# A late fourth part of Wq, an earlier key store, and first lo parts on VectorE in a gated cross-attention kernel

**Trace summary.** One profiled execution on the slowest core, in us unless ns is written; L12 is line 12 of the kernel. 1 busy time (PEld: TensorE's weight loads), 2 busy tenths in 40 slices (PEclk: granted clock), 3 DMA queues, 4 the chain that ended last, 5 costly groups with the idle time before them and its releaser, 6 DMA issues.

```text
span 972.2 us, 19543 instructions
## 1 busy us (share of the span) xinstructions
PE 956.6 (98%) x7056; PEld 841.4 (87%) x7056; DVE 651.1 (67%) x1197; ACT 311.9 (32%) x563; POOL 260.5 (27%) x240
## 2 busy tenths in 40 slices
PE   8899999999999999999999999999999999999998
PEld 8788888888888888888886689999999999999998
DVE  6577797887877978879777995444444545544543
ACT  5344353453544534535445631101011011100100
POOL 3353443533534435335336830000000000000000
PEclk9999999999999999999999999999999999999999
DMA  8743553634635536346367721211111111111111
GB/s 323 229 143 122 178 165 110 193 106 142 195 118 174 167 112 190 108 141 195 116 206 239 259 101 66 65 65 65 65 65 65 65 57 35 59 43 65 65 44 44
DMA packets 88736, 120.70 MB, mean 124 GB/s; under 512 B 9344, under 2 KB 70272, under 8 KB 86912
## 3 DMA queue, kind: packets, MB, share of 16 engines
q1 hardware_dynamic: 85936, 119.60, 38.9%
q10 hardware_dynamic: 2768, 0.67, 0.3%
HBM read 81.96 MB, written 37.75 MB: 123 GB/s over the span
## 4 chain that ended last, share of the span: by engine, by line
PE 91%; DVE 3%; DMA 2%; ACT 1%; ACTq 1%; issue 1%; POOL 1%; SPq 0%; POOLq 0%; DVEq 0%
PE sc L805 17%; PE pj L689 16%; PE pj L937 14%; PE kvb L937 7%; PE sc L756 6%; PE pvb L787 6%; PE tb L774 6%; PE kvb L659 4%; PE kvb L655 4%; PE pvb L791 3%; PE pj L978 2%; PE tb L921 1%; PE pj L675 1%; DMA Qstack<-mT 1%; PE sc L764 1%; DVE negmax L1239 1%
## 5 line engine op out<-in xcount | busy, mean ns | idle before, releaser
L554 POOL TENSOR_TENSOR psum_k<-probT 128x512 f32<-128x512 f32 x128 | 166.9, 1307 | 267.2 <-ACT probT L1024 267.2
L1239 DVE TENSOR_REDUCE negmax<-sc 128x2 f32<-128x512 f32 x256 | 164.7, 685 | 57.0 <-PE sc L756 55.7
L689 PE MATMUL pj<-xnT,W_hi 128*128 128x256 f32 x960 | 176.0, 282 | 0.0
L1024 ACT ACTIVATE probT<-tb 128x512 f32<-128x512 f32 x256 | 139.1, 595 | 68.7 <-PE tb L774 68.6
L805 PE MATMUL sc<-W_hi,yhl 128*128 128x512 f32 x480 | 154.7, 398 | 0.2 <-POOL yhl L588 0.2
L689 PEld LDWEIGHTS pj<-xnT,W_hi 128*128 128x128 f32 x960 | 148.0, 189 | 1.2
L689 PE MATMUL pj<-xnT,W_lo 128*128 128x256 f32 x480 | 134.5, 280 | 0.0
L937 PE MATMUL pj<-Wb_hi,x2T 128*128 128x386 f32 x512 | 134.0, 342 | 0.0
L1259 DVE RECIPROCAL rsum<-pvb 128x256 f32<-128x256 f32 x64 | 112.3, 1755 | 15.5 <-PE pvb L791 15.5
L805 PEld LDWEIGHTS sc<-W_hi,yhl 128*128 128x128 f32 x480 | 90.0, 188 | 22.3 <-POOL yhl L588 0.6
L618 POOL TENSOR_TENSOR veps<-mv,eps 128x1 f32<-128x1 f32 x16 | 5.3, 330 | 351.3 <-DVE mv L1381 351.3
(11 more groups left out here) (148 smaller groups left out, 1537.8 us busy)
## 6 DMA issues: line engine op xcount, KB each, us to landing
Qstack<-q_scratch SPq DMA_DIRECT2D x192, 128.0 KB, 2.7
q_scratch<-Qhl SPq DMA_DIRECT2D x64, 256.0 KB, 2.1
xb<-x SPq DMA_DIRECT2D x16, 512.0 KB, 5.3
ctxb_raw<-ctxT SPq DMA_DIRECT2D x16, 512.0 KB, 5.5
yT_scratch<-y_sb SPq DMA_DIRECT2D x64, 128.0 KB, 1.7
yraw<-yT_scratch SPq DMA_DIRECT2D x16, 512.0 KB, 4.9
x<-x SPq DMA_DIRECT2D x16, 512.0 KB, 3.4
out<-x SPq DMA_DIRECT2D x15, 512.0 KB, 2.6
```

What stands on the lines that cost most here:

```text
L554: nc.gpsimd.tensor_tensor(psum_k[:, g, :], probT[:, s % 2, 0, g, :], probT[:, s % 2, 1, g, :], ALU.add).then_inc(pk_ok, 1)
L689: last = nc.tensor.matmul(pj[m % 2][:, 0:T], wq_tile(w, k, m), xnT[:, h, k, :], start=k == 0 and w == HI and h == HI, stop=k == KC - 1 and ...
L1024: nc.scalar.activation(probT[:, s % 2, kc, 2 * pair:2 * pair + 2, :].rearrange("p g t -> p (g t)"), tb[f % 2][:], ACT.Exp, scale=SCALE).th ...
L1239: nc.vector.tensor_reduce(negmax[:, s % 2, qc, 2 * pair:2 * pair + 2], sc[f % 2][:].rearrange("p (g k) -> p g k", g=2), axis=AX.X, op=ALU.max,
```

**Timings so far.**

| | before |
|---|---|
| median of 3 runs | 975.4 us |
| the profiled execution's own time | 974.0 us |
| its span | 972.2 us |
| TensorE matmul busy | 956.6 us (98%) |
| VectorE busy | 651.1 us (67%) |
| ScalarE busy | 311.9 us (32%) |
| GpSimd busy | 260.5 us (27%) |
| TensorE's share of the chain that ended last | 91% |

**Reference program.**

```python
def xattn(query, key, value):                 # 8 batches, 256 tokens, 1024 wide
    Q = query @ Wq + bq                       # 32 heads of 32
    K = key @ Wk + bk                         # 8 key heads, each for 4 query heads
    V = value @ Wv + bv
    scores = einsum('bhgqd,bhkd->bhgqk', Q, K) / sqrt(32)
    y = einsum('bhgqk,bhkd->bhgqd', softmax(scores), V)
    return y @ Wo + bo
x = x + tanh(g_xattn) * xattn(layernorm(x), ctx, ctx)
x = x + tanh(g_ffn) * ffn(layernorm(x))       # gate, top 2 of 8 experts, rank 16 LoRA on one base matrix
```

**Patch.** SyncE: the store of the first keys goes ahead of the first query loads, and their load ahead of query 1's; the load of Wq's fourth quarter moves from the preamble to unit 0, behind query 4's store, and the loads of the next context's first half and of the next x, which follow in the program, now stand behind both. ScalarE and GpSimd make that quarter's hi and lo parts at the end of unit 0 instead of before it. The lo part of the second half of Wq's first quarter moves from GpSimd to VectorE. ScalarE makes the hi part of Wq's third quarter before that of Wv. In the last batch VectorE makes a lo part of Wo before a query's lo part instead of after it.

```diff
 SyncE, preamble
             queries_out(0, 1)
+            keys_out(0, 0)
             queries_in(0, 0)
-            keys_out(0, 0)
+            keys_in(0, 0)
             queries_in(0, 1)
-            keys_in(0, 0)
...
             keys_out(0, 1)
-            load_w1(wq, 3, wq_ld)
             queries_in(0, 2)
 SyncE, batch
                     if s == 0 and not last:
+                        if first:
+                            for q in q_made(b, s, last):
+                                queries_out(*q)
+                            load_w1(wq, 3, wq_ld)
                         sp.wait_ge(ctx_used, b + 1)
                         load_ctx(b + 1, 0)
...
-                    for q in q_made(b, s, last):
-                        queries_out(*q)
+                    if not (first and s == 0):
+                        for q in q_made(b, s, last):
+                            queries_out(*q)
 GpSimd, preamble
-            pool.wait_ge(wqhi_ok[0], 2)
-            nc.gpsimd.tensor_tensor(W1[LO][:, 0, :, P:], W1[RAW][:, 0, :, P:], W1[HI][:, 0, :, P:].bitcast(F32),
-                                    ALU.subtract).then_inc(wqlo_1b, 1)
             pool.wait_ge(wkvhi_ok[1], 1)
             nc.gpsimd.tensor_tensor(Wkv[LO][:, 1], Wkv[RAW][:, 1], Wkv[HI][:, 1].bitcast(F32), ALU.subtract).then_inc(wkvlo_ok[1], 1)
-            w1_lo(3)
 GpSimd, batch
                     if s < 2 and not last:
                         ctx_lo(b + 1, s)
+                    if first and s == 0:
+                        w1_lo(3)
 ScalarE, preamble
             k_hi(0, 0)
+            w1_hi(wq_ld, 2, wqhi_ok[2])
             wkv_hi(1)
-            w1_hi(wq_ld, 2, wqhi_ok[2])
...
             maxima_in(0, 0)
-            w1_hi(wq_ld, 3, wqhi_ok[3])
 ScalarE, batch
                     if s < 2 and not last:
                         ctx_hi(b + 1, s)
+                    if first and s == 0:
+                        w1_hi(wq_ld, 3, wqhi_ok[3])
 VectorE, preamble
             to_lo(wqhi_ok[0], 1, [w[:, 0, :, 0:P] for w in W1], wqlo_ok[0])
+            to_lo(wqhi_ok[0], 2, [w[:, 0, :, P:] for w in W1], wqlo_1b)
             for h in range(2):
                 ctx_lo(0, h)
 VectorE, batch
+                    if last and s < NKV - 1:
+                        for n in WO_DVE[s]:
+                            wo_lo(n)
                     if last:
                         for q in q_made(b, s, last):
                             q_lo(*q)
-                    if last and s < NKV - 1:
-                        for n in WO_DVE[s]:
-                            wo_lo(n)
```

**Outcome.** The edit hardly moved the run time (-0.39%).

The kernel takes 972.25 us (median of 12 runs, 971.49 to 973.49) against 975.9 us before (12 runs, 973.11 to 979.34): ratio 0.9961, 95% interval 0.9951 to 0.9972, about 3.7 us less. The forecast was 972.8 us. The traced run after is of 973.49 us (span 971.7 us), its slowest; the traced run before was of 974.0 us (span 972.2 us), 1.9 us under that kernel's median. So the two traces stand only 0.5 us apart, and part of the 3.7 us can't be seen in them.

The account below looks back on a forecast made before the run. TensorE, busy 98% of the span, was taken as the bound. Of 6.1 us in reach (969.3 us), a late query 6 and its new wait left about 2 us of lead there; forecast 972.8 us, range 969 to 977.

Parts of the forecast that it names:

- up to 6.1 us were in reach: Between 10 and 70 us: two TensorE waits, 2.6 and 1.1 us, plus 2.4 us of low clock; would give 969.3 us.
- the fourth quarter's lo part would be ready at about 57.3 us: Wq's late load leaving at about 43 us, plus 9.75 us to its hi part and 4.53 us on GpSimd.
- a new wait stands in front of query 6 and the low clock with it: Ahead of query 6, a wait with its lower clock takes the old one's place; lead about 2 us, not 6.
- ScalarE's queue would hold the next exponentials behind the late hi part: End of unit 0: ScalarE's in-order queue holds unit 1's exponentials behind Wq's late fourth-quarter hi part; no size given.
- a lead of 2 us at query 6 is kept: Query 6, after the lo part ready at about 57.3 us, can begin about 2 us earlier than before.
- The step that failed: First lo parts moved between VectorE and GpSimd: mostly free time lost between the engines, nothing counted beyond the keys' wait.
- the 1.1 us put down for the keys: TensorE's 1.1 us wait for the stacked keys, in reach because the key store is sent earlier.

Follow-up runs that it names:

- two further traces with the old start: The unedited kernel before, traced again (976.18 us), and the kernel before with only the last batch's new order (975.73 us).

**Why the prediction was right in its time and wrong in where the gain comes from.**

The forecast was 972.8 us, the kernel takes 972.25 us. The main cause of the gain is not the late load of Wq's fourth quarter: with every part of the change but the late load the kernel took 970.17 us, 5.6 us under the 975.79 us measured beside it, and with the late load alone 977.75 us, 2.0 us over, with an interval that just touches no change. What wins is the keys' store and load ahead of the query loads (3.2 us, from 973.35 to 970.17 us, timed in two sessions) and the lo and hi parts in their new places, together with the last batch's order (2.0 us, from 975.36 to 973.35 us); the late load gives back 2.1 us of it (from 970.17 to 972.25 us).

- That up to 6.1 us were in reach (2.6 us of wait for the maxima row, 1.1 us for the stacked keys, 2.4 us of low clock): near in size. V of batch 0 is written 6.3 us earlier than in the trace before, but 2.3 us of that stand at the first scores already (30.72 against 33.00 us), twice what was put down for the keys.
- That the fourth quarter's lo part would be ready at about 57.3 us, from a load at 43, 9.75 us to its hi part and 4.53 us on GpSimd: right within 0.6 us. The load left at 42.69, the lo part began at 53.26 and took 4.58 us, and query 6 began at 57.89 us. The path was another, though: the hi part was ready at 52.7 us, and GpSimd came to it only behind the next context's lo part (50.95 to 53.31 us), which the forecast named and left out of its sum.
- That a new wait stands in front of query 6 and the low clock with it: right that they come, wrong in place. TensorE waited 3.5 us for the next context's lo part, ahead of matmuls 4.5 us before query 6 (53.36 against 57.89 us), and 0.9 us at query 6; the clock of 47 to 62 us fell to 0.77.
- That ScalarE's queue would hold the next exponentials behind the late hi part: right, though no row read beforehand showed it. They began at 53.09 us, after that part; the scores for them were done at 49.86 us.
- That a lead of 2 us at query 6 is kept: too large for these two traces. It was 1.5 us (59.36 to 57.89), and only 0.2 us of it stood at V of batch 1; from query 6 to 62 us the granted clock was 0.56 after the change, and 1.00 before.
- **The step that failed**: "The first lo parts moved between VectorE and GpSimd mostly free time that the two engines lose to each other; I count nothing for them beyond the keys' wait", and with it the 1.1 us put down for the keys. These parts are the gain: 2.0 us for the lo and hi parts, 3.2 us for the keys. The lo and hi parts alone leave the first scores where they were (32.99 us), but let the fourth quarter's load leave 2.2 us earlier in its old place (32.11 against 34.34 us), so that the wait for the maxima row is 2.0 us and the clock of 47 to 62 us 0.93, against 2.6 us and 0.84. With the earlier keys as well the first scores begin at 31.39 us, the wait is 1.6 us and the clock stays at the upper level (1.00). The late load, from which the forecast took the removal of that wait, puts 3.5 and 0.9 us of wait in its place.

That a wrong sum met the time is in part luck: two errors stood against each other, the gain of the first parts put too low and the late load taken to win more than it loses. And the trace before that it was read from was a good run of that kernel. In two further traces with the old start a cast of 8 elements per partition on VectorE took 4.18 and 3.89 us where it takes 0.17 us by itself, because it came just behind the start of GpSimd's lo part of the fourth quarter, and V of batch 1 was written at 116.28 and 117.41 us, not at 115.81. In these three traces the maxima row held TensorE up where the fourth quarter landed at 42.1 us, and the cast where it landed at 40.3 and 41.0 us.

Of the 3.7 us between the medians the traced pair shows 0.5 us. The other traces show two places where the rest can lie. One is the later V of batch 1 just named, up to 1.6 us. The other is a low clock in the last batch, about 2.3 us, in two of the three traces with that batch's old order and in none of the five with the new one. The new order alone left the median where it was (975.73 against 975.36 us, ratio 0.9997, 95% interval 0.9982 to 1.0012), but its slowest run took 977.94 us, against 980.33 us beside it. So the narrower spread after the change (2 us, against 6 us) may be in part its doing; how the 3.7 us split is not shown.

What makes the late load dear is its release. It and the loads behind it wait for query 4's store at 42.3 us although the maxima row landed at 39.3 us, and the DMA engines move next to nothing from 38 to 42.5 us (1 GB/s). With the same loads released by the row itself (39.19 us) the wait for the context went, the clock of 47 to 62 us stayed at 1.00, and the kernel took 969.29 us.

**What to carry to other kernels.**

When a load is moved out of the way of a small urgent transfer, release it by the landing of that transfer, and not by the next convenient store: what stands behind it in the same queue moves with it, and here 3.5 us of idle DMA engines cost 3 us at the end. A change of several parts is best priced part by part, also those that look like tidying: here the place of the keys' store and load, the engine of one lo part and the order of two hi parts, with the last batch's order, won 5.6 us, and the move that names the change lost 2.1 us. And one trace of a kernel whose runs spread over 6 us shows one of several courses; a second trace of the same kernel named another releaser for the same gap.

**What the runs showed of the hardware.**

The maxima's casts on VectorE, and its instructions with two inputs in SBUF, stood still for as long as GpSimd was in a two-input instruction that had started first. In the second trace of the kernel before, the 128x8 cast took 4.18 us beside GpSimd's lo part of 42.27 to 46.78 us, and 0.17 us without it; the 128x2048 lo part took 5.01 us behind one of GpSimd and 2.29 us by itself. Not everything that reads SBUF waits: the batch-norm statistics of x, two instructions with one input in SBUF, took 1.29 us at 51.26 us in the trace after, inside GpSimd's 50.95 to 53.31 us, as elsewhere. The reciprocal from PSUM at 53.47 us took 1.75 us inside GpSimd's 53.26 to 57.84 us, as elsewhere. The Trainium skill, "SBUF — State Buffer", section "Who interferes with whom", says that VectorE and GpSimd share one pair of ports, that a cast in a mode that uses both of VectorE's ports contends for it, and that whoever issues first has it for the whole instruction while the other fully blocks. By that rule the trace agrees: the cast ended at 46.80 us, right behind the instruction that it waited for.

The maxima row, 4 KB in each of two transfers, took 6.57 us from its second issue to its landing with 1 MB of weights and the next context under way (the first trace before), and 1.76 us when they were held back until it had landed (the trace after). It has a queue of its own, issued by ScalarE, and that did not keep it from waiting.

A gap of 2.59 us at 43.4 to 46.0 us was followed by the lower level in the trace before: twelve matmuls of the context product took 2.56 us there and 1.43 us later. With the shorter gap of 1.6 us, with all but the late load, the clock stayed at the upper level. The length of the gap alone did not decide it: with all but the late load and the key store a gap of 2.0 us, up to 45.1 us, was followed by a clock of 0.93 in 47 to 62 us, while with the late load alone one of 2.3 us, up to 33.8 us, left 1.00 in 33 to 47 us.
